# A fused attention and expert kernel: rotation weights ahead of the transposes, split tables, gates one layer sooner

**Profiler page.** How to read it: one execution, slowest core, us unless ns; L and a number is a source line. 1 busy time by engine, 2 the same in 40 slices (tenths; PEclk the granted TensorE clock), 3 DMA queues, 4 the chain that set the end, 5 groups by cost and what they waited for, 6 DMA issues and landing times.

```text
span 163.6 us, 2451 instructions; the slowest of 8 cores (162.0 to 163.6 us)
## 1 busy us (share of the span) xinstructions
PE 155.6 (95%) x775; PEld 107.1 (65%) x775; DVE 119.3 (73%) x239; ACT 102.8 (63%) x197; POOL 101.3 (62%) x90
## 2 busy tenths in 40 slices
PE   5998999999999999999999999999998999999980
PEld 2356775775564747477455636987875888888970
DVE  3638999999596979789673872568587875699154
ACT  3076989989468776778585955617764491486021
POOL 5694778499679684799830330260069999997021
PEclk9999999999999999999999999999999999999997
DMA  4993451333130301213120234000047998000001
GB/s 126 244 276 131 129 156 35 85 128 95 63 120 20 98 0 33 87 30 104 53 92 1 83 115 129 2 0 2 20 115 264 298 400 318 14 4 0 0 0 66
DMA packets 7765, 16.10 MB, mean 98 GB/s; under 512 B 1156, under 2 KB 2632, under 8 KB 7752
## 3 DMA queue, kind: packets, MB, share of 16 engines
q1 hardware_dynamic: 7176, 14.76, 28.1%
q10 hardware_dynamic: 576, 1.18, 2.6%
HBM read 13.58 MB, written 0.85 MB: 88 GB/s over the span
## 4 chain that ended last, share of the span: by engine, by line
PE 68%; DMA 14%; issue 8%; POOL 3%; DVE 3%; ACT 2%; ACTq 1%; POOLq 0%; DVEq 0%; SPq 0%
PE ps_score L749 8%; PE ps_acc L763 7%; PE ps_score L750 7%; DMA tables_pack<-in_tables 7%; PE ps_guard L705 6%; PE ps_turn L705 4%; DMA k_b<-spill_gate 4%; PE ps_acc L970 3%; PE ps_acc L967 3%; PE ps_acc L968 3%; PE ps_guard L690 2%; PE ps_turn L690 2%; PE ps_turn L944 2%; PE ps_score L944 2%; PE ps_score L950 2%
## 5 line engine op out<-in xcount | busy, mean ns | idle before, releaser
L1089 DVE TENSOR_REDUCE rowmax<-ps_guard 128x1 f32<-128x512 f32 x34 | 22.7, 682 | 8.1 <-PE ps_guard L705 7.9
L1528 POOL TENSOR_TENSOR u_b<-rot_a,u_a 78x512 fp32r<-78x512 f32 x16 | 20.8, 1301 | 10.6 <-ACT u_a L1341 10.5
L1516 POOL TENSOR_TENSOR rot_a<-rot_a,rot_b 128x512 f32<-128x512 f32 x16 | 20.5, 1282 | 5.0 <-DVE rot_b L1085 4.8
L749 PE MATMUL ps_score<-u_a,k_a 128*128 128x512 f32 x56 | 23.0, 412 | 0.1
L750 PE MATMUL ps_score<-u_b,k_b 107*128 107x512 f32 x56 | 22.2, 396 | 0.0
L1582 POOL TENSOR_TENSOR u_b<-prob,u_a 128x512 fp32r<-128x512 f32 x12 | 15.2, 1296 | 10.0 <-ACT u_a L1467 9.8
L1089 DVE TENSOR_REDUCE rowmax<-ps_turn 128x1 f32<-128x512 f32 x30 | 19.9, 682 | 0.1
L1412 ACT ACTIVATE prob<-ps_score 128x512 f32<-128x512 f32 x28 | 16.5, 596 | 4.5 <-PE ps_score L750 4.0
L1412 ACT ACTIVATE over_vals<-ps_score 128x512 f32<-128x512 f32 x24 | 14.1, 594 | 7.2 <-PE ps_score L750 7.2
L763 PE MATMUL ps_acc<-prob,vhead 128*32 128x512 f32 x64 | 16.5, 604 | 0.0
L749 PEld LDWEIGHTS ps_score<-u_a,k_a 128*128 128x128 f32 x56 | 10.5, 188 | 6.6 <-issue 2.3
(11 more groups left out here) (270 smaller groups left out, 403.1 us busy)
## 6 DMA issues: line engine op xcount, KB each, us to landing
k_b<-spill_gate SPq DMA_DIRECT2D x6, 512.0 KB, 7.1
k_a<-spill_gate SPq DMA_DIRECT2D x5, 512.0 KB, 10.7
stage<-in_keys SPq DMA_DIRECT2D x8, 256.0 KB, 3.0
stage<-in_values SPq DMA_DIRECT2D x8, 256.0 KB, 3.1
u_b<-u_a SPq DMA_DIRECT2D x8, 112.0 KB
prob<-in_main SPq DMA_DIRECT2D x1, 643.0 KB, 11.0
tables_pack<-in_tables ACTq DMA_DIRECT2D x1, 512.0 KB, 10.7
spill_k<-u_b SPq DMA_DIRECT2D x2, 256.0 KB, 2.2
```

What stands on the lines that cost most here:

```text
L749: mm(o, k_a[:, slot(h), keys_at], u_a[:, slot(h), :], start=True, stop=False)
L1089: eng.tensor_reduce(rowmax[:, n // TICKS, n % TICKS:n % TICKS + 1], work["guard", n][0], X, ALU.max)\
L1516: eng.tensor_tensor(rot_a[:, h % 2, :], rot_a[:, h % 2, :], rot_b[:, h % 2, :], ALU.add)\
L1528: eng.tensor_tensor(u_b[0:D, slot(h), :], rot_a[0:D, h % 2, :], u_a[0:D, slot(h), :].bitcast(F32), ALU.subtract).then_inc(s["u_lo_done"], 1)
```

**Old kernel.**

| what | value |
|---|---|
| time, median of 3 runs | 165.32 us (164.99 to 165.43) |
| the profiled execution's own time | 165.42 us |
| its span, slowest core (6) | 163.6 us |
| spans of the cores | 162.0 to 163.6 us |
| PE busy | 155.6 us (95%) |
| DVE, ACT, POOL busy | 119.3, 102.8, 101.3 us |
| chain that ended last | PE 68%, DMA 14%, issue 8% |
| of it, the load of the tables | 7% |
| of it, the load of the first gate rows | 4% |
| mean granted TensorE clock | 0.991 to 0.998 |

**Computes.**

```python
def reference(x, ...):
    xn = _layernorm(x)
    s = attention(xn, Wq, bq, Wk, bk, Wv, bv, Wo, bo)      # one complex head, softmax over 512 keys
    # branch with 16 heads of 8, relative positions, then 32 experts, 4 chosen per token
    y = _layernorm(xn, ln1_g, ln1_b)
    q, k, v = y @ wq, y @ wk, y @ wv                        # split into 16 heads
    p = concat([sin(ang), cos(ang)]) @ wp                   # ang = distance * inv_freq
    att = softmax((q.k + q.p[distance]) * scale)
    src = xn + (att @ v) @ wo
    x2 = _layernorm(src, ln2_g, ln2_b)
    sel = sigmoid(x2 @ sel_w)
    scores, idx = top_k(sel, 4)
    gate = (one_hot(idx, 32) * scores[..., None]).sum(-2)   # tokens x 32 experts
    h = relu(einsum("bsd,edh->bseh", x2, keys))
    src = src + einsum("bseh,ehd,bse->bsd", h, values, gate)
    return x + s * silu(src)
```

**Patch.** Two of four warming matmuls are dropped, and `turn_weights(0)` goes ahead of the transposes on TensorE and ahead of `xfT` on ScalarE. The `cos` half of the tables stays on ScalarE's queue, the `sin` half goes on SyncE's ahead of `main`. The second move of rotation weights (`own_weights(1)`) is issued later. The gates are turned ahead of layer 5 where it was layer 6, the first gate row by matmul comes after layer 9 where it was after layer 10, and VectorE does five `stored` where it did four before its loop. Gate rows 10 and 11 are sent by a DMA each.

```diff
-WARM = 4
+WARM = 2
-GATES_AT = 6
-ROWS_AHEAD = 4
+GATES_AT = 5
+ROWS_AHEAD = 5
...
             at = n % len(sent_room)
+            if e == STORED:
+                return sent_room[at][:, 0, :], (s["first_sent"], 16)
             return sent_room[at][:, (e - STORED) % SENT, :], (s_sent[at], 16 * (n // len(sent_room) + 1))
...
# SyncE
-            for name, src in (("first", first_in), ("front", front_in), ("back", back_in), ("main", main_in),
-                              ("key_b", key_b_in), ("late", late_in)):
+            for name, src in (("first", first_in), ("front", front_in), ("back", back_in)):
+                eng.dma_start(packs[name], src).then_inc(s[f"{name}_in"], 16)
+            eng.dma_start(sin_u, tables_in[:, S:2 * S]).then_inc(s["tables_in"], 16)
+            for name, src in (("main", main_in), ("key_b", key_b_in), ("late", late_in)):
                 eng.dma_start(packs[name], src).then_inc(s[f"{name}_in"], 16)
...
             for m in front_steps:
                 moves(m - LEAD)
-                if m == 6:
-                    own_weights(1)
...
             for q in range(NQ):
                 for n in range(TICKS):
                     moves(TICKS * q + n)
+                    if q == 0 and n == 5:
+                        own_weights(1)
...
+                if n == 0:
+                    eng.dma_start(sent_room[0][:, 0, :], spill_gate[e, :].partition_broadcast(P)).then_inc(s["first_sent"], 16)
+                    eng.dma_start(sent_room[0][:, 1, :], spill_gate[e + 1, :].partition_broadcast(P)).then_inc(s_sent[0], 16)
+                    continue
                 eng.dma_start(sent_room[at], spill_gate[e:e + SENT, :].partition_broadcast(P)).then_inc(s_sent[at], 16)
...
# TensorE
             wait("first_in", 16)
+            wait("turn_in", 16)
+            turn_weights(0)
             for t in range(T):
                 wait("zn_ready", t + 1)
                 i = tr(ps_turn[:, 0, t * P:(t + 1) * P], zn[:, t, :], ident)
             i.then_inc(s["zT_ps"], 1)
-            wait("turn_in", 16)
-            turn_weights(0)
...
                 hidden(k)
-                if k == STORED:
+                row = k + ROWS_AHEAD - STORED - 4
+                if row == 0:
                     wait("pick_done", 1)
                     wait("gateT_done", 1)
-                if k >= STORED:
-                    gate_row(k - STORED)
+                if row >= 0:
+                    gate_row(row)
...
# VectorE
-                        wait("tables_in", 16)
+                        wait("tables_in", 32)
...
-            eng.tensor_copy(gateT[0:E], gate_rows).then_inc(s["gateT_hi"], 1)
-            wait("gateT_hi", 1)
+            chain(eng.tensor_copy(gateT[0:E], gate_rows))
...
# ScalarE
-            for name, src in (("turn", turn_in), ("key_a", key_a_in), ("tables", tables_in)):
+            for name, src in (("turn", turn_in), ("key_a", key_a_in)):
                 eng.dma_start(packs[name], src).then_inc(s[f"{name}_in"], 16)
+            eng.dma_start(cos_u, tables_in[:, 0:S]).then_inc(s["tables_in"], 16)
...
             wait("first_in", 16)
+            turn_weights(0)
             wait("zT_ps", 1)
             eng.activation(xfT[:, :], ps_turn[:, 0, :], ACT.Identity, bias=norms[:, 1:2], scale=norms[:, 0:1])\
                 .then_inc(s["xfT_ready"], 1)
-            turn_weights(0)
```

More of the change, by code:

```diff
@@ L268, in build @@
                  "attnT_ps attnT_ready wo_ps src2_done bvar brstd z2_ready z2T_ps x2T_ready x2_hi_done "
-                 "x2_lo_done logit_ps esel_done dve_chain gate_ready gateT_ps gateT_hi gateT_done hid_ps "
+                 "x2_lo_done logit_ps esel_done dve_chain gate_ready gateT_ps first_sent gateT_done hid_ps "
                  "relu_done gsel_ps stored_gated fused_gated hid_hi_done hid_lo_done held_hi_done held_lo_done "
```

**Predicted.** TensorE, busy 95% of the span, has almost no gaps from the first guard (16.2 us) to the last expert. Front -0.4, gates about -0.1, rows already done some -0.1: 165.3 - 0.6 = 164.7 us, between 163.9 and 165.5.

**Effect.** The kernel now needs 2.6% more time.

The kernel became slower: 169.78 us (median of 4 runs, 168.53 to 170.13) against 165.19 us of the kernel before (4 runs, 164.99 to 165.43). The ratio is 1.0255, with a 95% interval of 1.0219 to 1.0291.

The account below looks back on a forecast made before the run.

Parts of the forecast that it names:

- the sum: Whole kernel: front -0.4 us, gates about -0.1, rows already done some -0.1; 165.3 - 0.6 gives 164.7 us.
- way to the other side: Front: with two warming matmuls fewer, rotation weights run slowly or wait for their load, holding transposes back 1 us; 166.0 us.
- moving the rotation weights ahead of them fills idle time.: Front, TensorE: transposes wait for normed tokens, not weights, so the first query comes forward by 0.1 us at most.
- the front's gain: Ahead of the first guard: sooner tables and rotation weights moved ahead of the transposes together give -0.4 us.
- The tables: Front, VectorE's first rotation: both halves on two queues land before 12 us, ending a 1.05 us wait; 0.5 us gained.
- The 0.5 us: Front: rotation begins near 12.3 instead of 12.8 us, less whatever the next wait, for keys moved by DMA, keeps.
- The gates: Layers 5 to 14: TensorE waits 0.7 us longer, repaid from 1.11 us at layer 14, of which 0.3 stays; about -0.1 us.
- rows already done: Gates: rows already done give some -0.1 us on top of the gates' about -0.1 us.

**Why the prediction was wrong.**

The forecast was 164.7 us, faster by 0.6 us; measured were 169.78 against 165.19 us, 2.55% slower.

**The main cause.** With two warming matmuls TensorE runs out of work at 5.4 us, before it works at the faster of its two rates: in the profiled execution the two matmuls took 3.78 us on seven of eight cores, all at the lower rate, and 3.48 us on one. Some cores then stay at the lower rate through the first queries; such a core is called caught here. Two cores of that execution were caught, until about 15 and 17 us. The slower of them took 2.05 us for a query where an undisturbed core took 1.10, began the first head's turn 5.30 us later and ended 5.5 us later; the time is that of the slowest core. The experiment that shows it: with only the two warming matmuls put back, no core of the profiled execution ran a first query at the lower rate, and the kernel took 166.72 us instead of 169.78. With the order undone instead and the two matmuls still missing, five of eight cores of the profiled execution ran their first query wholly or partly at the lower rate, without any wait for a load, and the kernel took 167.49 us.

Matmuls of the same shape differ by a factor of about two, that between TensorE's two clock levels, 1.2 and 2.4 GHz: the weight loads of queries and keys follow each other at 0.43 us on an undisturbed core and at 0.85 us on a caught one. The level is read from these durations alone, as the profile's granted clock is 1.00 on the caught core too. The Trainium skill ("TensorE: Matmul & The Clock Gate", Part 1: The HAM clock gate) says that "the default state is throttled, and activity releases the throttle". The trace agrees: 2.05 us a query on the cores caught after two warming matmuls, 1.10 us on all eight cores after four.

**The first step that failed: two warming matmuls fewer stood in the sum at nothing.** They were named only as a way to the other side. With the weights left behind the transposes, dropping them alone moved the kernel from 165.40 to 167.49 us, 2.1 us.

**The second: "moving the rotation weights ahead of them fills idle time."** The transposes were said to wait for the normed tokens, so that there was idle time to fill. That was read on one core, the profile's, which warmed for 5.09 us and then waited 0.34 us for the tokens. On the other seven cores of the kernel before, the warming took 5.10 to 6.69 us and the transposes followed it without such a wait. The idle time in which the weights cost nothing was the one that they already filled, while ScalarE made `xfT`. With the weights ahead and four warming matmuls TensorE did the weights for 1.22 us, and then stood idle for 1.11 us waiting for `xfT`; that kernel took 166.72 us, and with the weights behind again it took 165.40, so the order costs 1.3 us by itself.

**The way to the other side was named, but too small.** The prediction gave slow or late weights 1 us and 166.0 us (its own terms make that 165.7, or 166.1 without the front's gain). Both things happened: on the slowest core the weights began 1.60 us later than on an undisturbed one, and ran slowly, 6.83 to 9.38 us. What was left out is that the lower rate does not end with the weights: the queries and keys behind them lost another 2.62 us up to the first turn.

**The tables: -0.4 us for the front, measured as nothing.** The wait of 1.05 us for the tables is gone, as foretold. But only two of the eight cores of the kernel before had such a wait; there, on the others, VectorE waited 0.74 to 0.75 us for the turn's matmul. A core that warmed for 6.11 us began its first rotation at 12.62 us with the tables in one load and also with the tables in two. In the kernel with the tables and gates alone the slowest core was one whose warming took 6.71 us, and tables that come sooner do nothing for it. The 0.5 us was also too much for the core that had the wait: on the other cores a rotation begins about 0.6 us behind the start of its matmul (12.62 after 12.03), and not some 0.4, which leaves 0.3 us. The time of the slowest core is won only where every core that can become the slowest has the wait.

**The gates: -0.1 us, and -0.1 more for rows already done, measured as nothing.** The mechanism was as described: the gates came no sooner, the wait for them grew from about 0.3 to 0.97 to 1.00 us on every core, and the wait for the first fused product went from 1.11 us on the core that was read to 0.26 to 0.28 us on all. But on the other cores that second wait had been none to 0.76 us, so it could not pay for the first. From the gates' first weight load to the end of the span the kernel before took, in its profiled execution, 48.4 to 48.7 us on five cores and 49.2 to 49.5 on the three with the longest waits; with tables and gates changed alone it is 49.0 to 49.4 us on all eight. So the gates gained up to 0.5 us where the prediction had read them, and cost about as much on five cores. Tables and gates together gave 165.40 us, ratio 1.0004 (0.9991 to 1.0017). The two were not run apart.

What stays open: which core is caught. In the three profiled executions with two warming matmuls every caught core had stood idle behind the warming, for 0.64 us or more, and no core that idled less was caught. But idle time alone does not decide it: one core idled 1.65 us and had the upper rate behind it, another idled 0.64 us and did not. And both parts of the front together cost 2.55%, where apart they cost 0.84% and 1.39%; the remaining 0.3 points would fit weights that take 2.55 us instead of 1.22 on a caught core and stand in the path, but that is not shown, as they are as large as the intervals.

**What to carry to other kernels.**

Matmuls that warm an engine are not spare time to be cut: here they bridged the gap to the first real work, and the gap has to stay bridged on the slowest-starting core and not only on the one that the profile shows. Work that is moved ahead "into idle time" should be checked on all cores for whether the idle time is there, and whether it did not already hide behind something where it stood. Where the time is that of the slowest of several cores, a wait that only some cores have is worth little, and a mishap that strikes any one of them costs its full price.

**What the runs showed of the hardware that was not expected.**

The same warming of four matmuls, begun at the same 1.66 us, took 5.09 to 6.69 us on the eight cores of one execution of the kernel before, since it changes from the lower to the upper rate at another moment on each: the weight loads stand 0.85 us apart up to 4.38 us on core 6, but up to 6.94 us on core 1. The Trainium skill ("TensorE: Matmul & The Clock Gate", Part 1: The HAM clock gate) calls the number of slow matmuls at the start "run-variable". The trace agrees, here with a spread of 1.6 us between the cores of one execution.

The granted clock of the profile did not show any of this. Two stretches of core 4 of the changed kernel (window and its length, then busy time and instructions of PE, PEld, DVE, ACT and POOL, the granted clock, DMA share and GB/s):

```profile
8.00:12.00 4.00, 3.04 (x12) 2.40 (x11) 0.75 (x1) 1.46 (x2) 4.00 (x5) 1.00 0.96 285
12.00:16.00 4.00, 4.00 (x6) 1.35 (x4) 0.75 (x1) 1.46 (x3) 0.40 (x1) 1.00 0.14 49
```

The clock reads 1.00 in both, and the core's mean 0.999, while TensorE works at half rate: from 12 to 16 us it is busy all the time, yet from its first query to the first turn it takes 5.38 us (11.44 to 16.82) where core 0 takes 2.76 us (8.76 to 11.52). The rate is seen in the duration of like matmuls and in the distance of their weight loads, not in that column, and a busy time of 4.00 of 4.00 us hides it.
